# Grouped attention: gate logits from eight extra columns of the value and output products

**Trace summary.** One profiled execution on the slowest core, in us unless ns is written; L12 is line 12 of the kernel. 1 busy time (PEld: TensorE's weight loads), 2 busy tenths in 40 slices (PEclk: granted clock), 3 DMA queues, 4 the chain that ended last, 5 costly groups with the idle time before them and its releaser, 6 DMA issues. The chain is left out here.

```text
span 3480.0 us, 68590 instructions
## 1 busy us (share of the span) xinstructions
PE 2574.1 (74%) x24634; PEld 1686.5 (48%) x24634; DVE 2038.7 (59%) x5869; ACT 1366.5 (39%) x2937; POOL 1776.6 (51%) x2004
## 2 busy tenths in 40 slices
PE   1248893554889756899998999664788886999573
PEld 1127882333588624466655555353233332555362
DVE  4275534433523266568873788512799998788413
ACT  1021221211212132536663566323667662566333
POOL 5614772444057721239993023454688885123554
PEclk8669996765899978999998899787899998999786
DMA  9105883110069773501100111122212120111133
GB/s 375 61 2 134 210 215 85 54 58 25 19 170 223 186 227 69 234 18 20 19 10 11 22 23 32 43 76 80 95 58 98 49 98 13 19 26 31 44 84 93
DMA packets 220291, 296.21 MB, mean 85 GB/s; under 512 B 34144, under 2 KB 177023, under 8 KB 213728
## 3 DMA queue, kind: packets, MB, share of 16 engines
q1 hardware_dynamic: 175648, 252.99, 23.4%
q0 software_dynamic: 44352, 39.40, 6.1%
HBM read 183.97 MB, written 102.50 MB: 82 GB/s over the span
## 5 line engine op out<-in xcount | busy, mean ns | idle before, releaser
L3884 POOL TENSOR_TENSOR l3am_db<-l3am_du,l3am_bs 128x1024 f32<-128x1024 f32 x127 | 297.9, 2368 | 39.6 <-DVE l3am_hh L4122 35.8
L4122 DVE TENSOR_TENSOR_SCAN l3am_hh<-l3am_dA,l3am_db 128x1024 f32<-128x1024 f32 x128 | 292.2, 2283 | 0.9 <-ACT l3am_dA L4022 0.8
L1217 POOL TENSOR_TENSOR l2a_pT<-l2a_pT,kept 128x512 int32<-128x512 int32 x213 | 264.0, 1288 | 30.6 <-ACT l2a_pT L1423 30.6
L3159 POOL DMA_INDIRECT l0f_table<-l0f2e_y,l0f2e_idx x128 | 178.8, 1397 | 158.3 <-DVE l0f2e_idx L3123 110.4
L3159 POOL DMA_INDIRECT l0f_table<-l0f1e_y,l0f1e_idx x128 | 182.0, 1422 | 143.2 <-DVE l0f1e_y L3125 89.7
L4253 PE MATMUL l3am_y<-l3am_hc,ident 128*128 128x512 f32 x512 | 242.1, 596 | 0.0
L4022 ACT ACTIVATE l3am_dA<-l3am_dl,l3am_al 128x512 f32<-128x512 f32 x256 | 166.2, 682 | 130.6 <-DVE l3am_hh L4122 127.0
L1304 DVE CUSTOM_DVE_ANT_0 l2a_junk<-l2a_s,addend 128x256 f32<-128x256 f32 x486 | 176.3, 420 | 37.4 <-PE l2a_s L1540 29.6
L1297 DVE TENSOR_REDUCE l3f1a_mx<-l3f1a_s 128x2 f32<-128x512 f32 x243 | 156.5, 685 | 41.0 <-PE l3f1a_s L1540 32.4
L1297 DVE TENSOR_REDUCE l3f2a_mx<-l3f2a_s 128x2 f32<-128x512 f32 x243 | 156.5, 684 | 39.9 <-PE l3f2a_s L1540 32.4
L1423 ACT ACTIVATE l3f2a_pT<-l3f2a_e 128x512 f32<-128x512 f32 x241 | 132.7, 596 | 84.8 <-PE l3f2a_e L1563 82.6
(11 more groups left out here) (855 smaller groups left out, 6990.5 us busy)
## 6 DMA issues: line engine op xcount, KB each, us to landing
l3am_bs<-l3a_b SPq DMA_DIRECT2D x32, 1024.0 KB, 6.5
l0f1m_w<-in_L_ffn_expert_w SPq DMA_DIRECT2D x64, 384.0 KB
l0f2m_w<-in_L_ffn_expert_w SPq DMA_DIRECT2D x64, 384.0 KB
l1a_top<-l1a_kernel SPq DMA_DIRECT2D x16, 1024.0 KB, 12.1
l0f_rows<-blank SPq DMA_DIRECT2D x8, 1930.0 KB, 15.5
l0f1m_w<-in_L_ffn_expert_w SPq DMA_DIRECT2D x64, 192.0 KB
l0f2m_w<-in_L_ffn_expert_w SPq DMA_DIRECT2D x64, 192.0 KB
l3f_rows<-blank SPq DMA_DIRECT2D x8, 1440.0 KB, 11.8
```

Source lines behind the costliest of these rows:

```text
L1217: self.nc.gpsimd.tensor_tensor(t, t, self.kept[:, f // 8 % 2, :].unsqueeze(1).to_broadcast([P, 2, 2 * P]), ALU.mult).then_inc(self.cut_g, 1)
L3159: g.indirect_dma_start(out=tables[p], out_offset=bass.IndirectOffsetOnAxis(ap=idx[u % RING][:, a:a + 1], axis=0), in_=y[u % RING][:, a, :] ...
L3884: G.tensor_tensor(db[n % DB][:, :].rearrange("p (j t) -> p j t", j=CC), du[k % 2][:, :, :], bs[s // QUARTER][:, s % QUARTER, :].unsqueeze( ...
L4122: V.tensor_tensor_scan(hh[n % HH][:, :], dA[n % 2][:, :], db[n % DB][:, :], 0.0, ALU.mult, ALU.add).then_inc(h_ready, 1)
```

**Starting point.**

| | us |
|---|---|
| time, median of three | 3482.52 (3479.1 to 3487.34) |
| profiled execution, its own time | 3481.71 |
| its span | 3480.0 |

**Reference program.**

```python
def _rmsnorm(x, w):
    var = jnp.mean(x * x, axis=-1, keepdims=True)
    return w * (x * jax.lax.rsqrt(var + EPS_NORM))
...
def _gqa(x, qw, qb, kw, kb, vw, vb, ow, ob):
    ...
    attn = jax.nn.softmax(scores, axis=-1)
    out = jnp.einsum('bhqk,bhkd->bhqd', attn, v)
    out = out.transpose(0, 2, 1, 3).reshape(B, S, D)
    return out @ ow + ob
...
def _moe(x, gate_w, w1, w2):
    ...
    logits = x_flat @ gate_w
    probs = jax.nn.sigmoid(logits)
    _, sel = jax.lax.top_k(probs, TOP_K)
    ...
    ranks = jnp.take_along_axis(jnp.cumsum(em, axis=0), flat_sel[:, None], axis=1)[:, 0] - 1
    ...
src = x + _gqa(x, qw, qb, kw, kb, vw, vb, ow, ob)
src = _rmsnorm(src, norm1_w)
src = src + _moe(src, gate_w, w1, w2)
```

**Change tried.** The logits of a row are the product of the normed row and the gate weights. The row is a scale factor times (x + attention output), weighted by norm1_w. The change therefore puts norm1_w times the gate weights into eight more columns of the value weights, and the output weights times those into eight more columns of the output weights. Every value and output product is 136 columns wide instead of 128. DVE adds the two shares of a logit and multiplies them by the row's scale factor. The turning of rows, its copy and the gate product are gone. Ranks of groups 0 to 5 are made one or two rounds sooner, those of groups 6 and 7 stand in a PSUM bank of their own, and the rounds end with b = 16; the last group is worked off behind them, its row copy on ACT. The normalisation of the last two blocks is done in one pass. The values' copy on DVE is four operations instead of two. In the opening the extra columns are made by PE, ACT and DVE, two more weights are loaded, the first four blocks' clearing transfer (none) is left out, the maxima's transfer goes ahead of the queries' and keys', and 12 + 48 products of the identity with itself (keep_clock, until now in the window attention alone) are added. The core of the diff (deleted functions that are shown above, constructors and semaphores are left out):

```diff
+    WIDE = D + 8
...
+    def rank_bank(self, n):
+        return self.bank if n < GROUPS - 2 else self.last_bank
...
     def ranked(self, b):
-        early, late = self.group(b, 7), self.group(b, 6)
-        return early if early is not None and early < self.LATE else late if late is not None and late >= self.LATE else None
-    def passes(self, b):
-        return sum(self.group(a, 5) is not None or self.ranked(a) is not None for a in range(b))
-    def sp(self, sp, w):
-        sp.dma_start(self.wg[:, :], w["L3_ffn_gate_w"]).then_inc(self.gate_in, 16)
+        n = self.group(b, 5)
+        return n if n is not None and n < GROUPS - 2 else None
...
     def pool(self, g, b, step_done):
-        if self.group(b, 4) is not None:
-            self.pool_row(g, self.group(b, 4))
-        tiles = self.tiles(b)
-        for k, (n, t) in enumerate(tiles):
+        for k, (n, t) in enumerate(self.tiles(b)):
             if t == 0:
                 self.pool_begin(g, n)
             if b < self.paced_until:
-                g.wait_ge(step_done, 16 * b + (7 + 5 * k if len(tiles) == 2 else 4 + 3 * k))
+                g.wait_ge(step_done, 16 * b + 4 + 3 * k)
             self.pool_tile(g, n, t)
             if t == TPG - 1:
                 self.pool_end(g, n)
+        n = self.group(b, 4)
+        if n is not None:
+            self.pool_row(g, n)
+    def pool_last(self, g):
+        for n in (GROUPS - 2, GROUPS - 1):
+            self.pool_begin(g, n)
+            for t in range(TPG):
+                self.pool_tile(g, n, t)
+            self.pool_end(g, n)
...
+    def dve_mix(self, v, wide):
+        self.nc.vector.tensor_scalar(wide[:, D:], self.wg[:, :], self.nwc[:, 0:1], None, ALU.mult).then_inc(self.mixed, 1)
+    def dve_mixed(self, v, wide):
+        E = self.E
+        v.wait_ge(self.mixes, 1)
+        self.nc.vector.tensor_copy(wide[:, D:], self.bank[:, 2 * D:2 * D + E]).then_inc(self.mixed, 1)
+        self.nc.vector.tensor_copy(self.from_bias[:, :], self.bank[:, 2 * D + E:2 * D + 2 * E]).then_inc(self.mixed, 1)
+    def dve_from_x(self, n):
+        ext = self.bank[:, 0:2 * self.WIDE].rearrange("p (t w) -> p t w", t=2)[:, :, D:]
+        return self.nc.vector.tensor_tensor(self.from_x[n % 8][:, :, :], ext,
+                                            self.from_bias[:, :].unsqueeze(1).to_broadcast([P, 2, self.E]), ALU.add)
+    def dve_from_out(self, n):
+        ext = self.bank[:, 0:2 * self.WIDE].rearrange("p (t w) -> p t w", t=2)[:, :, D:]
+        self.nc.vector.tensor_tensor(self.before_root[n % 2][:, :, :], ext, self.from_x[n % 8][:, :, :], ALU.add)
+    def dve_logits(self, v, n, y):
+        v.wait_ge(self.finished, n + 1)
+        self.nc.vector.tensor_tensor(self.lg[n // 2 % 2][:, 2 * (n % 2):2 * (n % 2) + 2, :], self.before_root[n % 2][:, :, :],
+                                     y.unsqueeze(2).to_broadcast([P, 2, self.E]), ALU.mult).then_inc(self.lg_ready, 1)
...
+    def dve_slots(self, v, n):
+        V, E, K = self.nc.vector, self.E, self.K
+        v.wait_ge(self.made, n + 1)
+        V.tensor_copy(self.read[n % 2][:, :, :].rearrange("p t e -> p (t e)"), self.rank_bank(n)[:, 0:TPG * E]
+                      ).then_inc(self.copied, 1)
...
     def dve(self, v, b, u):
+        n = self.group(b, 4)
+        if n is not None and n < GROUPS - 2:
+            if u == 2:
+                self.dve_gates(v, n)
+            if u == 3:
+                self.dve_choose(v, n)
+            if u == 6:
+                self.dve_weights(v, n)
         if u == 2 and self.ranked(b) is not None:
-            self.dve_slots(v, b, self.ranked(b))
-        if self.group(b, 5) is not None:
-            if u == 3:
-                self.dve_gates(v, self.group(b, 5))
-            if u == 4:
-                self.dve_choose(v, self.group(b, 5))
-            if u == 6:
-                self.dve_weights(v, self.group(b, 5))
-    def act_front(self, a, b):
+            self.dve_slots(v, self.ranked(b))
+        n = GROUPS - 2
+        if (b, u) == (self.LAST - 1, 6):
+            self.dve_gates(v, n)
+        if (b, u) == (self.LAST - 1, 7):
+            self.dve_choose(v, n)
+        if (b, u) == (self.LAST, 1):
+            self.dve_weights(v, n)
+            self.dve_slots(v, n)
+    def dve_last(self, v, source_rows):
+        source_rows()
+        n = GROUPS - 1
+        self.dve_gates(v, n)
+        self.dve_choose(v, n)
+        self.dve_weights(v, n)
+        self.dve_slots(v, n)
...
+    def act_mix(self, a):
+        a.wait_ge(self.wo_turned, 1)
+        self.nc.scalar.activation(self.woT[:, :], self.bank[:, 0:2 * D], ACT.Copy).then_inc(self.woT_ready, 1)
...
+    def act(self, a, b, u):
         n = self.group(b, 4)
-        if n is not None:
-            a.wait_ge(self.fronted, n + 1)
-            self.nc.scalar.activation(self.xT[n % 2][:, :], self.bank[:, :], ACT.Copy).then_inc(self.xT_ready, 1)
...
+        if u == 1 and n is not None and n < GROUPS - 2:
+            self.act_exp(a, n)
+        if (b, u) == (self.LAST - 1, 6):
+            self.act_exp(a, GROUPS - 2)
+    def act_last(self, a):
+        n = GROUPS - 1
+        self.act_exp(a, n)
+        a.wait_ge(self.scaled, TPG * (n + 1))
+        a.wait_ge(self.sent[n % 2], self.PER * ((n - self.DEPTH) // 2 + 1))
+        a.wait_ge(self.row_ready, n)
+        self.nc.scalar.activation(self.row[n % self.DEPTH][:, :, 0:D], tiles4(self.source, n), ACT.Copy
+                                  ).then_inc(self.row_ready, 1)
...
+    def pe_mix(self, pe, wo, wv, bo):
+        t, m, b = self.nc.tensor.transpose, self.nc.tensor.matmul, self.bank
+        t(b[:, 0:D], wo[:, 0:D], self.c.ident[:, :])
+        t(b[:, D:2 * D], bo[:, :], self.c.ident[:, :]).then_inc(self.wo_turned, 1)
+        pe.wait_ge(self.woT_ready, 1)
+        pe.wait_ge(self.mixed, 1)
+        E = self.E
+        m(b[:, 2 * D:2 * D + E], self.woT[:, 0:D], wv[:, D:], start=True, stop=True)
+        m(b[:, 2 * D + E:2 * D + 2 * E], self.woT[:, D:2 * D], wv[:, D:], start=True, stop=True).then_inc(self.mixes, 1)
+        pe.wait_ge(self.mixed, 3)
+    def pe_ranks(self, pe, n):
+        w, bank = TPG * self.E, self.rank_bank(n)
+        pe.wait_ge(self.before_ready, n + 1)
+        self.nc.tensor.matmul(bank[:, 0:w], self.c.ones_b[:, :],
+                              self.before[n % 2][:, :, :].rearrange("p t e -> p (t e)"), start=True, stop=False)
+        self.nc.tensor.matmul(bank[:, 0:w], self.c.below_b[:, :], self.mask[:, :, :].rearrange("p t e -> p (t e)"),
+                              start=False, stop=True).then_inc(self.made, 1)
...
+            n = b + 1
+            if self.real(n):
+                sp.wait_ge(self.mt_ready, n + 1)
+                sp.dma_start(self.qk[n % 4][8:P:32, :, 0, :], self.mxT[n % 2][:, :]).then_inc(self.mx_in, 16)
...
+                if n >= 4:
+                    sp.dma_start(self.qk[n % 4][8:P:32, :, 0, :], self.none[:, :]).then_inc(self.qk_in, 16)
...
+            for t in range(2):
+                out = self.va[n % 4][:, t, :, :].rearrange("p (r q i) c -> p r q i c", r=2, q=2)
+                src, bias = (x.rearrange("p (r q i d) -> p r q i d", r=2, q=2, i=4)
+                             for x in (self.pb[:, t * self.W:t * self.W + D], self.bv[:, t * D:(t + 1) * D]))
+                for q in range(2):
+                    self.nc.vector.tensor_tensor(out[:, :, q, :, 8 * q:8 * q + 8], src[:, :, q, :, :], bias[:, :, q, :, :],
+                                                 ALU.add)
+            m = self.r.dve_from_x(n)
...
-            m = self.by_quarters(slice(t * P, (t + 1) * P), self.xnT[:, t * P:(t + 1) * P], self.wv[:, :])
+            m = self.by_quarters(slice(t * self.W, (t + 1) * self.W), self.xnT[:, t * P:(t + 1) * P], self.wv[:, :])
...
+            if self.r and (b, u) == (self.NB, 1):
+                pe.wait_ge(self.p_ready, 16 * self.NB)
+                self.r.pe_ranks(pe, GROUPS - 2)
+            elif self.r and u == 1 and self.r.ranked(b) is not None:
                 pe.wait_ge(self.xnT_ready, min(b + 4, self.NB))
-                pe.wait_ge(self.finished, min(b - 1, self.NB))
-                self.r.pe(pe, b)
-            if self.r and u == 2:
-                self.r.pe_read(pe, b)
-            if self.r and u == 3:
-                self.r.pe_turned(pe, b)
+                pe.wait_ge(self.finished, b - 1)
+                self.r.pe_ranks(pe, self.r.ranked(b))
...
+                pe.wait_ge(self.qkT_ready, 2)
+                self.r.pe_mix(pe, self.wo, self.wv, self.bo)
...
-            if self.kept is not None and (b, u) == (-3, 4):
+            if (b, u) == (-3, 4):
                 keep_clock(self.nc, self.c, self.acc, 12)
-            elif self.kept is not None and b in (-2, -1):
+            elif b in (-2, -1):
                 keep_clock(self.nc, self.c, self.acc, 3)
...
+                at.r.dve_from_out(n)
...
+            def scale(n, y):
                 for t in range(2):
```

(87 more changed lines are left out.)

76 lines of the change are left out of this document (30 added, 46 removed).

**Estimate beforehand.** PE was taken to bound the steady rounds, a serial chain the end. Rounds 8 us, end 11 us and opening 1 us make 20 us for each attention, 40 for two: 3442 us, 8 in 10 between 3418 and 3466.

**Outcome.** Change in run time: +1.2%.

The changed kernel is slower. Its median is 3525.76 us (3518.92 to 3533.09, eight executions) against 3483.74 us of the kernel before (3473.11 to 3493.4, eight executions) on the same chip: a ratio of 1.0122, 95% interval 1.0105 to 1.014. The forecast was 3442 us. The profiled execution took 3529.41 us with a span of 3527.7 us, 47.7 us more than the span before (3480.0 us).

The account below looks back on a forecast made before the run.

Parts of the forecast that it names:

- PE bounds the rounds: Steady rounds of a grouped attention: PE sets their length, busy 230.27 of 236.00 us at full clock, DVE 186.33.
- Rounds 8 us shorter in each attention: Steady rounds: turned rows and gate products leave PE, eight more columns give back about 1 us; 8 us won.
- DVE's additions cost 1 us a block: Steady rounds: some five more small DVE operations a block, about 1 us, most but not all of it fitting beside PE.
- a rival in which DVE sets the pace: Rounds: DVE's added operations lose 32 us, fillers 8 us per opening, against 22 us won; 3500 us; slower overall 0.04.
- End 11 us shorter: After the last output sum: about 11 us to the last index instead of 19.5, row issues about 2258 instead of 2268.
- Opening 1 us shorter: Before the rounds: weight mixing adds a serial chain, but the clock, 0.78, should rise sooner; 1 us won.
- 60 filler products: Opening of a grouped attention: they cost PE some 8 us, while the clock there should rise sooner.

**Why the prediction was wrong.**

The forecast was 3442 us, and the changed kernel took 3525.76 us, 1.0122 times the kernel before. The main cause is a line that the forecast did not price: the change lets POOL (GpSimd) send the rows of a round, the work on one block of 256 tokens, when 4 and 7 of the round's 16 score tiles are finished, not 7 and 12. So four indirect DMA issues follow each other every 1.28 us. With this line alone in the kernel before, it took 3534.87 us, 1.0157 times as long. With this line alone undone in the changed kernel, it took 3472.6 us, 0.993 times the kernel before: the line costs the changed kernel 1.9% of the time. While the four issues go out, results of PE (TensorE) reach their readers 3.7 to 4.0 us after the shown end of the product, and DVE and ACT stand idle: four middle rounds of the first attention took 88.1 us, 75.9 us at the old pace, 73.9 us with each issue on its own, and 77.5 us in the kernel before.

Step by step:

- *PE bounds the rounds.* Borne out for the kernel before (PE busy 98% of them) and for the changed kernel at the old pace (73.21 of 75.9 us). Wrong for the changed kernel as it stood: 78.79 of 88.1 us, with idle stretches in it. A bound read from the kernel before holds only if the change leaves alone what else can stop that engine. The kernel before had a smaller delay of this kind beside its 98%: over the four rounds DVE stood idle for 5.8 us ahead of its copy of the values' product, with the issues in pairs.
- *Rounds 8 us shorter in each attention.* This is the step that failed: they took 21.7 and 25.7 us more. The forecast counted the work that PE loses and left out the spacing of work on POOL, an engine that looked free. The term was also too large by itself. With the pace as before the rounds took only 4.4 and 1.3 us less. Over four rounds the forecast took some 3.4 us of products off and put less than 0.5 back, and the rounds went from 77.5 to 75.9 us, PE's busy time from 75.24 to 73.21 us. With spaced issues the rounds took 13.0 and 7.9 us less and PE was busy for 71.21 us, but that is in part a gain of the spacing, which the change does not make.
- *DVE's additions cost 1 us a block.* Too much: its busy time over four rounds went from 62.61 to 64.38 us, 0.4 us a block. The forecast named a rival in which DVE sets the pace and the time is 3500 us. Its terms, 32 us of additions and 16 us of fillers against 22 us of shorter ends, add up to 3508 us. It came on the right side for a reason that the runs refute: with the same DVE work the rounds ran in 73.9 as in 88.1 us.
- *End 11 us shorter.* Right: from the last output sum to the first product of the experts' layer it was 10.6 and 10.2 us less, and the last index came 10.5 us behind the last sum where about 11 were forecast.
- *Opening 1 us shorter.* Wrong in sign: 1.5 and 4.2 us longer. In all seven kernels with the changed opening and its fillers it took 74.0 to 76.1 us, in the two with the old one 71.5 to 72.5 us. The clock did rise, from 0.79 to 0.97 of full speed (full is 2.4 GHz), but the stretch was not shorter for it. The 60 filler products, of the identity with itself, (120 instructions) kept PE busy for 17.3 us, where some 8 us were forecast. Without them the clock was 0.78 and the attentions reached their first output sum after 75.1 and 71.3 us. They are not the cause of the loss either, as the kernel without them still took 1.0092 times the kernel before.
- *The other suspects.* With the order of two transfers undone the kernel took 1.0114, with the rank copy made at once 1.0096 times the kernel before, both no different from 1.0122 within the intervals; with both and the old pace 0.9934, which is the old pace alone (0.993). In the kernel before with the new pace a wait of 4.6 us began and ended while none of PE's instruction transfers was under way, so instructions that came late are not the cause.

With the four issues spaced by three finished tiles each and all else as changed, the kernel took 3451.16 us, 0.9912 times the kernel before on its chip, 33 us less where 40 were forecast. That it comes near is in part luck: the rounds gain by the spacing, and the opening is longer, not shorter.

What stays open is the mechanism below: whether the making of the descriptors on GpSimd, their transfers, or something that both use holds back PE's results, and whether PE itself or only its signals are late. Issue size and place of the data were not varied. The Trainium skill, "SBUF — State Buffer", section "Who interferes with whom", says that DMA never contends with a compute engine. No run here parts the transfers from their issue, so none tests that sentence for the transfers alone. The kernels differ only in when GpSimd issues the same DMAs, and the four rounds take 73.9 or 88.1 us: for the timing of a kernel, engines that compute are held up beside such DMAs, and there the measurement decides.

**What to carry to other kernels.**

Price every changed wait of an engine beside the critical path: it costs that engine nothing, but it sets how closely its work is packed beside the engine that is the bound. Indirect issues from POOL beside running matmuls did best here when they were spread over the round, one at a time with about 3 us between their starts. When a large change moves the time against its sum, put its smallest line alone into the old kernel, and take it alone out of the new one: here these two runs settled which line it was.

**What the runs showed of the hardware.**

Indirect row issues on GpSimd of about 1 us each, 1.28 us apart, went with late results of PE. The delay is that of an idle reader past the shown end of the product. Behind four in a row it was 3.7 to 4.0 us in the changed kernel, 2.4 to 4.6 us in the kernel before with the new pace, and 2.4 us at another product when the four came later in the round. Behind two in a row it was 1.0 us in the changed kernel with the old pace and 1.7 to 1.9 us in four rounds of the kernel before. Beside single issues it was 0.1 us. In most of these places the reader started again 0.8 to 1.2 us behind the end of the last issue of the row. Four in a row later in the round still cost: 82.8 us for four rounds against 75.9 in twos and 88.1 early.

The granted clock over those rounds was 0.89 in the kernel before with the new pace and 0.96 in the changed one, against 1.00 where they went in twos or one by one. Behind one wait of 4.6 us in the former it was 0.64 for 8.3 us, though PE was busy again. So a part of the longer rounds is a lower clock behind the stops of PE, by an estimate from these shares at most 10.0 and 3.5 us of four rounds.

A releaser's name can be wrong in such a place. The idle time ahead of the values' copy was put down to "remote", and others to a transfer of a tile of another layer; the clue was that two readers of PE's results started again within a tenth of a microsecond.
